# Causal attention on one core: a lag of 60 tiles between maxima and scores, and products with V in two halves

**Profile.** One profiled execution on the slowest core, in us unless ns is written; L12 is line 12 of the kernel. 1 busy time (PEld: TensorE's weight loads), 2 busy tenths in 40 slices (PEclk: granted clock), 3 DMA queues, 4 the chain that ended last, 5 costly groups with the idle time before them and its releaser, 6 DMA issues. The chain is left out here.

```text
span 2816.6 us, 46431 instructions
## 1 busy us (share of the span) xinstructions
PE 2338.9 (83%) x15864; PEld 1699.2 (60%) x15864; DVE 1806.4 (64%) x3075; ACT 1385.3 (49%) x2650; POOL 645.9 (23%) x952
## 2 busy tenths in 40 slices
PE   6688888888888888568754888599999999999999
PEld 5543333333333333257642647489898989898988
DVE  5476776777776776277754555545667666766665
ACT  3326666666666667335431111234566556655632
POOL 0001111122112112267754172450000000000071
PEclk9768998898898899578876997699999999999999
DMA  4544344455345443200002004132555555555541
GB/s 169 163 60 69 58 68 72 70 83 86 63 76 97 67 66 68 95 0 0 0 7 30 0 0 178 63 141 81 195 180 169 186 195 179 172 185 195 171 150 49
DMA packets 168261, 278.60 MB, mean 99 GB/s; under 512 B 18814, under 2 KB 100152, under 8 KB 161864
## 3 DMA queue, kind: packets, MB, share of 16 engines
q1 hardware_dynamic: 151384, 249.98, 35.0%
q0 software_dynamic: 6144, 16.79, 1.9%
q10 hardware_dynamic: 10608, 10.23, 1.1%
HBM read 207.42 MB, written 62.65 MB: 96 GB/s over the span
## 5 line engine op out<-in xcount | busy, mean ns | idle before, releaser
L681 DVE TENSOR_REDUCE maxes<-ps_m 128x1 f32<-128x512 f32 (+3 forms) x1280 | 703.5, 603 | 247.6 <-PE ps_m L761 167.5
L718 ACT ACTIVATE probs<-ps_s 128x512 f32<-128x512 f32 (+3 forms) x1280 | 600.7, 536 | 345.0 <-PE ps_s L779 343.3
L753 PE MATMUL ps_m<-k_stack,q_stack 64*128 64x512 f32 (+3 forms) x1280 | 530.8, 479 | 80.4 <-DVE maxes L681 45.7
L779 PE MATMUL ps_s<-q_stack,k_stack 64*128 64x512 f32 (+3 forms) x1280 | 499.9, 468 | 74.9 <-DMA q_stack<-ml 73.9
L753 PEld LDWEIGHTS ps_m<-k_stack,q_stack 64*128 64x128 f32 x1280 | 250.3, 209 | 437.5 <-DVE maxes L681 391.4
L796 PE MATMUL ps_o<-probs,v_stack 128*32 128x512 f32 (+3 forms) x2560 | 332.6, 596 | 1.0 <-POOL probs L662 0.8
L662 POOL TENSOR_SCALAR_AFFINE_SELECT probs<-probs 128x128 f32<-128x128 f32 x512 | 146.6, 294 | 725.9 <-ACT probs L718 714.5
L779 PEld LDWEIGHTS ps_s<-q_stack,k_stack 64*128 64x128 f32 x1280 | 242.0, 208 | 112.8 <-DMA q_stack<-ml 83.3
L145 PE MATMUL ex_ps_y<-moe_dnh,moe_hh 128*128 128x256 f32 x880 | 257.8, 293 | 48.7 <-DVE moe_hl L2047 48.4
L2163 ACT ACTIVATE moe_silu<-ex_ps_g 128x512 f32<-128x512 f32 (+1 forms) x259 | 137.4, 531 | 296.0 <-PE ex_ps_u L147 179.3
L2038 POOL DMA_INDIRECT v<-slots_out,slot x64 | 66.1, 1033 | 811.8 <-DMA slots_out<-moe_y 792.6
(11 more groups left out here) (246 smaller groups left out, 4712.8 us busy)
## 6 DMA issues: line engine op xcount, KB each, us to landing
moe_up<-in_w_up SPq DMA_DIRECT2D x123, 512.0 KB, 5.7
moe_dn<-in_w_down SPq DMA_DIRECT2D x41, 896.0 KB
q_stack<-q_k_hi SPq DMA_DIRECT2D x128, 128.0 KB, 3.8
k_stack<-q_k_hi SPq DMA_DIRECT2D x128, 128.0 KB, 5.4
moe_up<-in_w_up SPq DMA_DIRECT2D x41, 362.0 KB, 4.0
slots_in<-moe_zero SPq DMA_DIRECT2D x39, 256.0 KB, 2.1
moe_rows<-slots_in SPq DMA_DIRECT2D x39, 256.0 KB, 6.6
slots_out<-moe_y ACTq DMA_DIRECT2D x39, 256.0 KB, 4.3
```

The source lines that it names most:

```text
L681: dve.reduce_max(maxes[:, n % 2, i, c:c + 1], ps_m[:, m % BANKS, 0:w], AX.X).then_inc(max_used, 1)
L718: act.activation(probs[:, t % (2 * TPC), q0:], ps_s[:, t % BANKS, q0:], ACT.Exp, scale=SCALE)\
L753: mm = pe.matmul(ps_m[:, m % BANKS, 0:w], q_st[n % 2][0:ROWS, i * P:(i + 1) * P], k_st[n % 2][0:ROWS, c * CT:c * CT + w], start=True, stop ...
L779: pe.matmul(ps_s[:, t % BANKS, q0:], k_st[n % 2][ROWS:P, kt * P:(kt + 1) * P], q_st[n % 2][ROWS:P, c * CT + q0:(c + 1) * CT], start=True, ...
```

**Timings so far.**

| what | value |
|---|---|
| median of three runs | 2823.37 us |
| profiled execution | 2818.33 us, span 2816.6 us |
| maxima on TensorE (L753), first to last start | 150.2 to 1114.5 us |
| scores on TensorE (L779), first to last start | 183.4 to 1157.1 us |
| 183 to 1114 us: PE, DVE, ACT busy | 807.68, 685.53, 607.68 us of 931 |
| 183 to 1114 us: granted TensorE clock | 0.89 of full speed |

**Reference program.**

```python
# x: (2, 2048, 256), 16 heads of 16 columns
def attention(x, qkv_w, qkv_b, out_w, out_b):
    qkv = (x @ qkv_w + qkv_b).reshape(b, s, 3, h, hd)
    q, k, v = qkv[:, :, 0], qkv[:, :, 1], qkv[:, :, 2]
    logits = einsum('bqhd,bkhd->bhqk', q, k)
    logits = where(triu(ones((s, s)), 1), -inf, logits) * hd ** -0.5
    att = softmax(logits, axis=-1)
    out = einsum('bhqk,bkhd->bqhd', att, v).reshape(b, s, d)
    return out @ out_w + out_b
x = x + attention(layernorm(x), ...)
x = x + ternary_ffn(layernorm(x), ...)
x = x + ssm(layernorm(x), ...)
x = x + moe(layernorm(x), ...)
```

**Patch.** The lag goes from 52 to 60 tiles, so that a head's first score tile stands beside tile 20 of the next head's maxima. The low part of the maxima is made after the sixth tile rather than the fourth. SyncE issues the two rows of maxima ahead of the next head's stack loads, and the high one as soon as it is there. Each round's products with V are cut at column 256: the first half stands where the whole stood, the second two tiles later, with two pairs of score tiles between. `probs` has twelve buffers rather than eight.

```diff
@@ -422,6 +422,7 @@
               [(2, 0), (2, 1)] + [(1, kt) for kt in range(8)],
               [(3, kt) for kt in range(6)] + [(0, kt) for kt in range(4)]]
 NROUND = 10
+PROBS = 3 * TPC
 IN_B = {2: 2, 3: 6}
 A_ROWS = [32 * col for col in (3, 2, 1, 0)]
 B_ROWS = {2: 64, 3: 96}
@@ -440,8 +441,9 @@
 MAX_COLS += [(i, c, CT) for i in range(SEQ // P - 1, -1, -1) for c in range(i // TPC)]
 assert len(MAX_COLS) == NT
 
-CHUNK_AFTER, TURN_BEFORE, LOW_AFTER = 0, 4, 3
-LAG = NT + 12
+CHUNK_AFTER, TURN_BEFORE, LOW_AFTER = 0, 4, 5
+AHEAD = 20
+LAG = NT + AHEAD
 BANKS = 3
 HEADS = BATCH * H
 STACK = 3 * HD
@@ -538,7 +540,7 @@
         q_st = [sb(f"q_stack{u}", [P, SEQ], FR) for u in range(2)]
         k_st = [sb(f"k_stack{u}", [P, SEQ], FR) for u in range(2)]
         v_st = [sb(f"v_stack{u}", [P, SEQ // P, 32]) for u in range(3)]
-        probs = sb("probs", [P, 2 * TPC, CT])
+        probs = sb("probs", [P, PROBS, CT])
         maxes = sb("maxes", [P, 2, SEQ // P, 4])
         mx = sb("mx", [P, SEQ // P])
         mh = sb("mh", [SEQ // P, P], FR)
@@ -602,18 +604,18 @@
                 load_stacks(sp, 0, ROWS, b_in[0])
                 load_stacks(sp, 1, ROWS, b_in[1])
                 for n in range(1, HEADS + 2):
+                    if n <= HEADS:
+                        for r, part, ready in ((MROW, mh, m_hi), (MROW + 1, ml, m_lo)):
+                            sp.wait_ge(ready, n + START)
+                            sp.dma_start(q_st[(n - 1) % 2][ROWS + r:ROWS + r + 1, :].bitcast(F32)
+                                         .rearrange("o (t p) -> o t p", p=P), part[:, :].bitcast(F32))\
+                              .then_inc(mrow_in, 16)
                     if n + 1 < HEADS:
                         sp.wait_ge(max_ps, n * NT + START)
                         load_stacks(sp, n + 1, 0, a_in[(n + 1) % 2])
                     if n >= 2:
                         sp.wait_ge(o_copied, (n - 2) * 2 + 1 + START)
                         sp.dma_start(g.o_dump[n - 2, 1, ROWS:P, :], o_sb[ROWS:P, 1, :]).then_inc(dumped[1], 16)
-                    if n <= HEADS:
-                        sp.wait_ge(m_lo, n + START)
-                        for r, part in ((MROW, mh), (MROW + 1, ml)):
-                            sp.dma_start(q_st[(n - 1) % 2][ROWS + r:ROWS + r + 1, :].bitcast(F32)
-                                         .rearrange("o (t p) -> o t p", p=P), part[:, :].bitcast(F32))\
-                              .then_inc(mrow_in, 16)
                     if 2 <= n < HEADS:
                         sp.wait_ge(s_ps, (n - 1) * NT + START)
                         load_stacks(sp, n, ROWS, b_in[n % 2])
@@ -657,7 +659,7 @@
                     for s in range(NT):
                         c, kt, q0 = score_tile(s)
                         if kt >= c * TPC:
-                            diag = probs[:, s % (2 * TPC), q0:q0 + P]
+                            diag = probs[:, (n * NT + s) % PROBS, q0:q0 + P]
                             pool.wait_ge(p_ready, n * NT + s + 1 + START)
                             pool.affine_select(diag, diag, [[1, P]], ALU.is_ge, zero, base=0, channel_multiplier=-1)\
                                 .then_inc(p_causal, 1)
@@ -712,10 +714,10 @@
                 def exp(n, s):
                     t = n * NT + s
                     q0 = score_tile(s)[2]
-                    if s % TPC == 0 and t >= 2 * TPC:
-                        act.wait_ge(pv_done, t // TPC - 1 + START)
+                    if s % TPC == 0 and t >= PROBS:
+                        act.wait_ge(pv_done, (t - PROBS) // TPC + 1 + START)
                     act.wait_ge(s_ps, t + 1 + START)
-                    act.activation(probs[:, t % (2 * TPC), q0:], ps_s[:, t % BANKS, q0:], ACT.Exp, scale=SCALE)\
+                    act.activation(probs[:, t % PROBS, q0:], ps_s[:, t % BANKS, q0:], ACT.Exp, scale=SCALE)\
                        .then_inc(p_ready, 1)
 
                 def copy_b(n):
@@ -739,7 +741,7 @@
                             copy_a(n - 1)
                         if s == 28:
                             copy_b(n)
-                        if s == NT - 12 + TURN_BEFORE and n + 1 < HEADS:
+                        if s == NT - AHEAD + TURN_BEFORE and n + 1 < HEADS:
                             high(n + 1)
                 copy_a(HEADS - 1)
 
@@ -780,8 +782,8 @@
                               q_st[n % 2][ROWS:P, c * CT + q0:(c + 1) * CT], start=True, stop=True)\
                       .then_inc(s_ps, 1)
 
-                def times_v(n, r):
-                    if r == 0:
+                def times_v(n, r, half):
+                    if r == 0 and half == 0:
                         pe.wait_ge(v_in, n + 1 + START)
                         if n:
                             pe.wait_ge(o_copied, n * 2 + START)
@@ -790,21 +792,26 @@
                         pe.wait_ge(p_causal, n * 4 * TPC + (r - 5) * TPC + START)
                     for col in range(TPC):
                         c, kt, q0 = score_tile(r * TPC + col)
+                        q0, q1 = max(q0, half * CT // 2), (half + 1) * CT // 2
+                        if q0 >= q1:
+                            continue
                         bank = 1 if r < IN_B.get(col, 0) else 0
                         begins = r == 0 or r == IN_B.get(col, 0)
-                        ends = r == NROUND - 1 or r + 1 == IN_B.get(col, 0)
-                        mm = pe.matmul(ps_o[32 * col:32 * col + 32, bank, q0:], v_st[n % 3][:, kt, :],
-                                       probs[:, (n * NT + r * TPC + col) % (2 * TPC), q0:],
+                        begins = begins and half == 0
+                        ends = half == 1 and (r == NROUND - 1 or r + 1 == IN_B.get(col, 0))
+                        mm = pe.matmul(ps_o[32 * col:32 * col + 32, bank, q0:q1], v_st[n % 3][:, kt, :],
+                                       probs[:, (n * NT + r * TPC + col) % PROBS, q0:q1],
                                        start=begins, stop=ends, tile_position=(0, 32 * col))
-                    mm.then_inc(pv_done, 1)
+                    if half == 1:
+                        mm.then_inc(pv_done, 1)
 
                 pe.wait_ge(init, 3 + START)
                 pe.wait_ge(one_rows, 64 + START)
-                for k in range(LAG + HEADS * NT + TPC):
+                for k in range(LAG + HEADS * NT + 2 * TPC):
                     n, x, t = k // NT, k % NT, k - LAG
-                    r = t // TPC - 1
-                    if t % TPC == TPC - 1 and 0 <= r < HEADS * NROUND:
-                        times_v(r // NROUND, r % NROUND)
+                    for half, r in enumerate(((t - TPC - 3) // TPC, (t - TPC - 5) // TPC)):
+                        if t % TPC == (3, 1)[half] and 0 <= r < HEADS * NROUND:
+                            times_v(r // NROUND, r % NROUND, half)
                     if x == 0 and n < HEADS:
                         pe.wait_ge(a_in[n % 2], (n // 2 + 1) * LOADS + START)
                     if x == TURN_BEFORE and 1 <= n <= HEADS:
```

**Effect.** The edit saved 5.2% of the run time.

The changed kernel took 2672.57 us (median, 2664.1 to 2679.32), against 2820.9 us for the kernel before measured beside it: a ratio of 0.9482, 95% interval 0.9432 to 0.9532, some 148 us less. The prediction was 2710 us, 2665 to 2765. Runs of one kernel can fall on two times some 15 us apart (here 2664.1 and 2665.86, 2679.27 and 2679.32), so smaller differences between medians of four runs are not read.

A forecast was written before the change was run, and what follows sets the result against it. Attention was held back by score products waiting for the maxima row, with a slow clock behind, and by VectorE's reductions; 6.3 us saved less 2.4, net 3.9 times 30 is 117, less 5, gave 2710 us, range 2665 to 2765.

The forecast's parts named there:

- Stall and clock: Attention, per head: score products wait 2.5 us for the row of maxima, then 2.2 us are lost to the slow clock.
- The credit given to the lag: Attention: a lag of 60 puts eight more tiles, at least 5 us, before the row's use; with earlier issue the wait vanishes.
- The lag's price: Attention: more lag pairs narrow diagonal maxima with wide scores, costing an estimated 2.4 us more per head.
- 5 us at the end: End of attention: eight more score tiles from the longer lag cost 5 us once.
- a stretch of 6.3 us: Attention, per head: twelve narrow tiles said to take 6.3 us with TensorE full, 3.8 us of it three halved full-width products.
- The halves: Products with V in attention: halves leave VectorE buffered during a product, saving 1.6 us per head.
- seven gaps of 0.23 us: Attention, per head: VectorE idles 0.23 us a round while one product with V keeps TensorE; seven rounds, 1.6 us.
- the 0.2 us that two halves cost TensorE: Products with V: 256 columns take 0.64 us, so two halves cost 0.2 us more than one of 512.
- The sum: Attention: 2.5 + 2.2 + 1.6 saved, 2.4 lost, net 3.9 us a head times 30, less 5 us at the end.
- The way to a slower end: Attention: if the row still arrives late, 4.4 us times 30 are lost, near 2950 us; chance of slower 0.04.

**Why the prediction held, and which of its terms did not.**

**The main cause is the issue order of the two rows of maxima.** Moving their two DMAs ahead of the next head's stack loads and the store of the output behind them, with nothing else changed, took the kernel from 2820.76 to 2672.69 us; the whole change took 2672.57. The two rows' median time from issue to landing fell from 4.7 to 1.9 us (1.8 in the whole change), TensorE's wait for them from 73.9 us to 1.3, and the granted clock between 200 and 950 us rose from 0.89 to 1.00. The Trainium skill, "DMA: Bandwidth & Descriptors", section on queues, rings and completion order, says that each DMA engine takes the descriptors of one queue in ring order; the traces agree: with the order alone the rows land in 1.9 us though the loads follow 0.6 us behind in the head shown, and with the lag alone in 1.9 us too, issued 5.3 us after the last load in the head shown; only right behind the loads they take 4.7.

**Stall and clock: right.** The prediction put the stall at 2.5 us a head and the half clock behind it at 2.2 us, 4.7 together, and gave that back in 30 heads: 141 us. The order alone, which changes nothing else, gave 148 us, 4.9 a head. Before, a head ran 6.9 us at a granted clock of 0.56 after 3.3 us with TensorE nearly idle. The levels are those of the Trainium skill, "TensorE: Matmul & The Clock Gate", part 1: 1.2 and 2.4 GHz; the traces agree, with stretches near 0.5 (0.52 and 0.56 behind two stalls) and at 1.00. How the 4.9 us divide between wait and clock rests on the traces alone; no run has one without the other.

**The credit given to the lag: not needed.** The prediction let the eight more tiles of lag and the earlier issue remove the wait together. Either does it alone: a lag of 60 with the old order took 2697.19 us and showed no wait either. Once the rows are issued first, the lag buys nothing and costs: the whole change with the lag put back to 52 (and the low part after the fourth tile) took 2651.17 us, 21 us less.

**The lag's price: too high.** The prediction charged 2.4 us a head for narrow maxima beside wide scores, wider halved products included, and 5 us at the end. From first to last reduction a head took 25.6 us with the whole change (150.2 to 969.5 us, over 32) and 24.9 with the lag back at 52 (151.0 to 947.4): 0.7 us. The estimate started from a stretch of 6.3 us, taken for twelve narrow tiles; it holds ten, and all twelve took 7.2 us in one head before, 7.3 in a head with early rows, halves and a lag of 52 (549.27 to 556.56), and 8.1 in one after the whole change. VectorE's idle time before narrow reductions, of 384, 256 and 128 columns, grew by 1.4 us a head (81.5 us against 40.3, each in some 30 heads). But the low part, made two tiles later, no longer waits for the high one; that wait was 0.6 us a head (19.3 us in 31). The end was right: from the last reduction to the last score product 47.0 us (969.5 to 1016.5) against 42.7 (947.4 to 990.1).

**The halves: too much credit, and only on a condition.** The prediction had seven gaps of 0.23 us closed, 1.6 us a head. With the stall gone, halves took the kernel from 2672.69 to 2651.17 us, 0.7 us a head by these medians; by the traces, from first to last reduction, a head went from 25.8 to 24.9 us. VectorE's idle time before wide reductions fell by about half, not to nothing. The prediction charged the 0.2 us that two halves cost TensorE only to the narrow stretch; with halves TensorE no longer waits for VectorE and is busy 749.54 of 750 us, so it had no time left for more. That this is what kept the other half of the gaps open is argued from these rows, not tested. With the stall left in, halves alone took 2831.63 us, 0.3% slower than before: the clock between 200 and 950 us fell from 0.89 to 0.83. The prediction took the terms as a plain sum, and this one is not.

**The sum.** Predicted were 4.7 + 1.6 - 2.4 = 3.9 us in 30 heads, less 5, 112 us in all. Lag and halves nearly cancel: the whole change (2672.57 us) equals its issue order alone (2672.69), where the prediction had the two cost 0.8 us a head and 5 us at the end, 29 us. With the 7 us more that the stall gave back (148 against 141) that makes 36 of the 37 us by which the prediction was high. The halves were credited some 0.7 us a head too much and the lag charged 1.7 too much; that these two errors partly cancel is luck, and the time came out within 8 us of the lower end of the range. The way to a slower end, a row that is still late, did not happen.

**What to carry to other kernels.**

When an engine waits for a small DMA, look at what its queue was given just before it: a reorder of a few lines can remove the wait that a longer pipeline removes, here without the 24.5 us that the longer pipeline cost beside it. Charge a stall of TensorE with the slow stretch behind it as well as with the wait, and test each part of a joint change alone, since here one part carried all of the net gain, one cost time (the lag, once the rows came early), and one gained only once the first was in place.

**What was not expected of the hardware.**

- Closing gaps on VectorE did not help while the stall stood: with halves alone the waits were the same (75.6 us against 73.9), but the mean clock was 0.83 instead of 0.89.
- With a wait of at most 3.2 us for the rows, once per head of 30 us, the mean clock was 0.89; with 1.3 us of such waits in the whole phase it was 1.00.
- A full TensorE did not bring the clock back at once: at the end of attention in the kernel with early rows, halves and a lag of 52, its records fill all of a stretch of 32.05 us (958.05 to 990.10), and the granted clock in it was 0.50.
- One head's rows of maxima took 1.8 to 1.9 us at the least in every run, from issue to landing, and 4.7 to 4.8 us at the median with stack loads just ahead of them in the queue.
